# A vision tower with eight experts: the last two experts' rows are added to the output by indirect transfers as the first six are, and a few TensorE steps change order

**Profile.** One profiled execution on the slowest core, in us unless ns is written; L12 is line 12 of the kernel. 1 busy time (PEld: TensorE's weight loads), 2 busy tenths in 40 slices (PEclk: granted clock), 3 DMA queues, 4 the chain that ended last, 5 costly groups with the idle time before them and its releaser, 6 DMA issues.

```text
span 184.6 us, 4226 instructions
## 1 busy us (share of the span) xinstructions
PE 177.0 (96%) x1555; PEld 161.0 (87%) x1555; DVE 122.7 (66%) x287; ACT 111.2 (60%) x383; POOL 83.5 (45%) x79
## 2 busy tenths in 40 slices
PE   7999899999999999999899999999999999999991
PEld 2799587999988888887789899799899999999991
DVE  0765764891358777788856789889548665655653
ACT  3166892365586666668949343776955765866600
POOL 1057979495032333345541054204507558397600
PEclk9999999999999999999999999999999999999998
DMA  5999946738500000039210059998029899112314
GB/s 175 385 409 412 360 127 171 186 80 281 175 4 0 0 4 0 5 93 366 71 75 25 0 205 271 360 384 282 2 54 389 256 321 379 36 21 25 89 63 131
DMA packets 18657, 30.79 MB, mean 167 GB/s; under 512 B 1794, under 2 KB 14242, under 8 KB 18545
## 3 DMA queue, kind: packets, MB, share of 16 engines
q1 hardware_dynamic: 17278, 28.77, 46.6%
q0 software_dynamic: 672, 0.59, 2.5%
q10 hardware_dynamic: 688, 1.18, 1.8%
HBM read 26.31 MB, written 1.80 MB: 152 GB/s over the span
## 4 chain that ended last, share of the span: by engine, by line
PE 77%; ACT 7%; DVE 5%; DMA 4%; POOL 3%; issue 2%; SPq 1%; DVEq 1%; ACTq 0%
PE bank L1364 15%; PE bank L1104 14%; PE bank L1380 12%; PE bank L1205 8%; PE bank L1078 6%; PE bank L1185 4%; ACT e_sb L548 4%; PE bank L1168 4%; PE bank L1244 4%; DMA patches_sb<-patches 4%; PE bank L1156 3%; PE bank L1391 1%; POOL wv_lo L385 1%; PE bank L1151 1%; PE bank L1061 1%
## 5 line engine op out<-in xcount | busy, mean ns | idle before, releaser
L548 ACT ACTIVATE e_sb<-bank,neg_max 111x111 f32<-111x111 f32 (+1 forms) x96 | 31.7, 355 | 13.2 <-DVE neg_max L757 13.2
L403 POOL TENSOR_TENSOR e_sb<-e_sb,row_inv 111x444 f32<-111x444 f32 (+1 forms) x24 | 20.1, 844 | 35.7 <-DVE row_inv L776 35.7
L1364 PE MATMUL bank<-xe_sb,w 128*128 128x93 f32 x256 | 29.7, 274 | 0.0
L1364 PEld LDWEIGHTS bank<-xe_sb,w 128*128 128x128 f32 x256 | 29.2, 192 | 0.0
L435 POOL TENSOR_TENSOR w_lo<-w,w_hi 128x1024 fp32r<-128x1024 f32 x8 | 21.6, 2700 | 10.4 <-ACT w_hi L611 10.4
L611 ACT ACTIVATE w_hi<-w 128x1024 fp32r<-128x1024 f32 x16 | 16.1, 1051 | 9.7 <-PE bank L1380 9.7
L1104 PE MATMUL bank<-lnT_hi,w_hi 128*128 128x296 f32 x64 | 20.7, 324 | 0.2 <-DVE kT_sb L790 0.2
L548 ACT ACTIVATION_READ_ACCUMULATOR e_sb<-bank,neg_max 111x1 f32 (+1 forms) x96 | 20.9, 218 | 0.0
L1104 PE MATMUL bank<-lnT_hi,wqk_lo 128*128 128x296 f32 x64 | 19.2, 299 | 0.0
L1104 PE MATMUL bank<-lnT_lo,w_hi 128*128 128x296 f32 x64 | 19.0, 298 | 0.0
L655 ACT ACTIVATE bank<-bank,b_sb 128x93 f32<-128x93 f32 x64 | 15.8, 313 | 5.4 <-PE bank L1364 5.4
(11 more groups left out here) (166 smaller groups left out, 450.1 us busy)
## 6 DMA issues: line engine op xcount, KB each, us to landing
w<-w SPq DMA_DIRECT2D x16, 1024.0 KB, 7.4
patches_sb<-patches SPq DMA_DIRECT2D x3, 384.0 KB, 6.6
w_raw<-wv SPq DMA_DIRECT2D x1, 1024.0 KB, 9.4
w_raw<-wq SPq DMA_DIRECT2D x1, 1024.0 KB, 12.1
w_raw<-wk SPq DMA_DIRECT2D x1, 1024.0 KB, 15.1
wo_sb<-wo SPq DMA_DIRECT2D x1, 1024.0 KB, 17.4
patches_sb<-patches SPq DMA_DIRECT2D x4, 192.0 KB, 5.2
wT_sb<-wT ACTq DMA_DIRECT2D x2, 384.0 KB, 5.0
```

The lines of the kernel that those rows point to most:

```text
L403: pool.tensor_tensor(e, e, row_inv[0:n, g % 2, b, :].unsqueeze(2).to_broadcast([n, 4, n]), ALU.mult).then_inc(norm_ready, 1)
L548: act.activation(e_sb[0:n, g % 2, b, j, 0:n], score_bank(g, b)[0:n, j * W3:j * W3 + n], ACT.Exp, bias=neg_max[0:n, g % 2, b, j:j + 1], acc ...
L1364: last = mm(bank[UP_BANKS[q]][:, k * CAP:(k + 1) * CAP], w1_sb[e][:, c, hc * 128:(hc + 1) * 128], xe_sb[:, c, e, :], start=c == 0, stop=c ...
```

**Starting point.**

- time, median of 3 (range): 186.75 us (186.14 to 186.97)
- profiled execution: its time / its span: 186.42 us / 184.6 us
- PE (TensorE) busy: 177.0 us, 96%
- DVE (VectorE) busy: 122.7 us, 66%
- ACT (ScalarE) busy: 111.2 us, 60%
- POOL (GpSimd) busy: 83.5 us, 45%
- chain that ended last: PE / ACT / DVE / DMA: 77% / 7% / 5% / 4%
- granted TensorE clock, mean: 0.996

**Reference program.**

```python
h = tok(x)                                   # 16 images x 37 tokens = 592 rows of 256
h = h + attn(layernorm(h))                   # 16 heads, band, softmax, Wo
# mixture of experts on layernorm(h):
gates = softmax(x_flat @ router_w + router_b)          # 8 experts, two chosen for a token
pos = cumsum(expert_mask, axis=0) - 1                  # place in the expert, capacity 93
buf[e, pos] = x_flat                                   # dispatch
out = gelu(buf @ w1 + b1) @ w2 + b2                    # each expert on its 93 rows
y = einsum('ned,ne->nd', out[e_idx, pos], gates * valid)
return h + y
```

**Change tried.** All eight experts' rows are added by indirect transfers, directly to the output, which has 96 spare rows at its end for empty places and holds `h` beforehand. The transposes of the one-hot matrices, `combine`, the load of `sums`, the last additions and the stores go. In attention steps 8 and 9 the two halves of the transposes are issued apart, with VectorE's copies and maxima ordered to match; value unit 1 comes ahead of a transpose; `route(4)` comes ahead of `count(3)`, and half of `dispatch(3)` ahead of `count(4)`.

```diff
-NEAR = 2
-FAR = EXPERTS - NEAR
...
+        SPLIT_STEPS = (WO_STEP - 2, WO_STEP - 1)
...
             for t in range(NT):
-                set_sums(t)
+                set_out(t)
...
-            sp.wait_ge(y_added, 16 * FAR)
-            for i, (t, m, s, n) in enumerate(OUT_PARTS):
-                sp.dma_start(h_sb[0:n, t:t + m, :], sums[s:s + m * n, :].rearrange("(m p) n -> p m n", p=n))\
...
-            sp.wait_ge(out_sent, 16 * len(OUT_PARTS))
+            sp.wait_ge(out_set, 16 * NT)
+            sp.wait_ge(y_added, 16 * EXPERTS)
...
-                pool.indirect_dma_start(sums[:, :], bass.IndirectOffsetOnAxis(ap=row_at[:, e:e + 1], axis=0),
+                pool.indirect_dma_start(out[:, :], bass.IndirectOffsetOnAxis(ap=row_at[:, e:e + 1], axis=0),
                                         y_sb[:, e % 2, :], None, compute_op=ALU.add).then_inc(y_added, 16)
...
             for e in range(2, EXPERTS):
                 add_y(e - 2)
                 low_w2(e)
+            add_y(EXPERTS - 2)
+            add_y(EXPERTS - 1)
...
-            copy_pT(0)
...
-                if e == 0:
-                    copy_pT(1)
...
-                    for half in range(2):
-                        act.activation(pT_sb[:, half, 512:TOKENS],
...
-                    if early_max(step + 1):
+                    if step in SPLIT_STEPS:
+                        copy_eT(step - 1, (0,))
+                        inverse_sums(step, 0)
+                        if step + 1 == WO_STEP:
+                            low_oT(step - 2)
+                        row_max(step + 1, 0)
+                        copy_eT(step - 1, (1,))
+                        if step + 1 < WO_STEP:
+                            low_oT(step - 2)
+                        inverse_sums(step, 1)
+                    elif early_max(step + 1):
...
-                if e >= FAR:
-                    i = e - FAR
-                    dve.wait_ge(y_gated, e + 1)
-                    dve.tensor_copy(y_hi[:, i, :], y_sb[0:CAP, e % 2, :]).then_inc(y_hi_ready, 1)
...
-            for i, (t, m, s, n) in enumerate(OUT_PARTS):
-                dve.wait_ge(sums_in[i], 16)
-                dve.wait_ge(y_final, i + 1)
-                dve.tensor_tensor(h_sb[0:n, t:t + m, :], h_sb[0:n, t:t + m, :],
...
             project_v(0)
+            project_v(1)
             transpose_ln(NT - 2)
-            project_v(1)
+            project_v(2)
             transpose_ln(NT - 1)
-            for u in range(2, len(V_ORDER)):
+            for u in range(3, len(V_ORDER)):
                 project_v(u)
...
-                    pe.transpose(bank[GATE_BANKS[half]][0:CAP, TAIL_AT:TAIL_AT + n],
-                                 p_sb[0:n, NT - 1, FAR + half, :].bitcast(f32), ident[0:n, 0:n]).then_inc(gate_mm, 1)
+                    last.then_inc(gate_mm, 1)
...
                 scores(step)
+                if step - 1 in SPLIT_STEPS:
+                    transpose_e(step - 2, (1,))
                 if step:
                     project_qk(late_unit(step, 0))
...
+                if step in SPLIT_STEPS[1:]:
+                    transpose_e(step - 1, (0,))
                 if step >= 2:
                     weigh_v(step - 2)
                 project_qk(late_unit(step, 1))
-                if step >= 1:
+                if step == SPLIT_STEPS[0]:
+                    transpose_e(step - 1, (0,))
+                elif step >= 1 and step not in SPLIT_STEPS:
                     transpose_e(step - 1)
...
+            route(4)
             count(3)
-            route(4)
             dispatch(2)
+            dispatch(3, (0,))
             count(4)
-            dispatch(3)
+            dispatch(3, (1,))
             dispatch(4)
-            pe.wait_ge(oT_lo_ready, NG)
-            transpose_p(0)
...
                 if e == 1:
-                    pe.wait_ge(pT_ready, NEAR)
+                    pe.wait_ge(oT_lo_ready, NG)
...
             up(0)
-            transpose_p(1)
             up(1)
...
-            for e in range(FAR, EXPERTS):
-                combine(e)
...
-    sums = nc.dram_tensor("sums", (TOKENS + ROWS, D), mybir.dt.float32, kind="Internal").ap()
+    out = nc.dram_tensor("out", (TOKENS + ROWS, D), mybir.dt.float32, kind="ExternalOutput").ap()
```

More of the change, by code:

```diff
@@ L41, with build @@
 C_ID, C_EPS, C_TRI, C_ONE, C_SLOT, C_EXP, C_ML, C_MR, C_TOK, C_SPARE, C_END = 0, 128, 136, 264, 392, 488, 496, 608, 720, 730, 736
-NEAR = 2
-FAR = EXPERTS - NEAR
 ROWS = 96
 PARTS = 2 * EXPERTS + 2
-def build(nc, patches, wT, emb, consts, wq, wk, wv, bqk, bv, wo, bo, rw, rb, w1, b1, w2, b2, sums, out):
+def build(nc, patches, wT, emb, consts, wq, wk, wv, bqk, bv, wo, bo, rw, rb, w1, b1, w2, b2, out):
     f32, f32r, bf16, u32 = mybir.dt.float32, mybir.dt.float32r, mybir.dt.bfloat16, mybir.dt.uint32
@@ L104, in build @@
         p_sb = sb("p_sb", [128, NT, EXPERTS, CAP], f32r, r_qk)
-        pT_sb = sb("pT_sb", [CAP, NEAR, TOKENS], f32r, r_qk + 4 * PAIRS * TOKENS)
         e_sb = sb("e_sb", [W3, 2, 2, 4, W3], f32, r_e)
@@ L115, in build @@
         y_sb = sb("y_sb", [ROWS, 2, D], f32, y_at)
-        y_hi = sb("y_hi", [CAP, NEAR, D], f32r, y_at + 4 * 2 * D)
-        y_lo = sb("y_lo", [CAP, NEAR, D], f32r, y_at + 4 * (2 + NEAR) * D)
         hidden_hi = sb("hidden_hi", [128, 2, HC, CAP], f32r, y_at + 4 * 6 * D)
@@ L203, in build @@
         expert_in = [sem(f"expert_in{e}") for e in range(EXPERTS)]
-        out_sent = sem("out_sent")
-        sums_set, y_added = sems("sums_set y_added")
-        sums_in = [sem(f"sums_in{i}") for i in range(3)]
+        out_set, y_added = sems("out_set y_added")
         v_grouped, wT_hi_ready, wT_lo_ready, split_hi_ready, split_lo0_ready, split_lo_ready = sems(
@@ L211, in build @@
         (patch_mm, ln_T, v_mm, qk_mm, scores_mm, e_T, pv_mm, wo_mm, router_mm, count_mm, dispatch_mm, gate_mm,
-         gate_T, p_T, up_mm, down_mm, y_final) = sems(
+         gate_T, up_mm, down_mm) = sems(
             "patch_mm ln_T v_mm qk_mm scores_mm e_T pv_mm wo_mm router_mm count_mm dispatch_mm gate_mm "
-            "gate_T p_T up_mm down_mm y_final")
+            "gate_T up_mm down_mm")
         warm_mm = sem("warm_mm")
         rb_zero, rb_high_ready, rb_low_ready, rb_ready = sems("rb_zero rb_high_ready rb_low_ready rb_ready")
-        (h_ready, std_ready, lnT_hi_ready, lnT_ready, qk0_ready, exp_ready, oT_ready, pT_ready, gate_exp_ready,
+        (h_ready, std_ready, lnT_hi_ready, lnT_ready, qk0_ready, exp_ready, oT_ready, gate_exp_ready,
          xe0_ready, gate_rows_ready, gelu_table, gelu_ready) = sems(
-            "h_ready std_ready lnT_hi_ready lnT_ready qk0_ready exp_ready oT_ready pT_ready gate_exp_ready "
+            "h_ready std_ready lnT_hi_ready lnT_ready qk0_ready exp_ready oT_ready gate_exp_ready "
             "xe0_ready gate_rows_ready gelu_table gelu_ready")
@@ L225, in build @@
          slot_ready, p_ready, shifted_ready, gate_sum_ready, gate_inv_ready, gates_ready, gate_hi_ready,
-         gate_lo_ready, xe1_ready, slot_gate_hi_ready, slot_gate_ready, hidden_hi_ready, hidden_ready,
-         y_hi_ready, y_ready, out_ready) = sems(
+         gate_lo_ready, xe1_ready, slot_gate_hi_ready, slot_gate_ready, hidden_hi_ready, hidden_ready) = sems(
             "zeros_ready wo_hi_ready oT_lo_ready bf_ready stats_ready mv_ready rstd_ready ln_ready lnT_lo_ready w_hi_ready v_ready qk1_ready "
@@ L230, in build @@
             "slot_ready p_ready shifted_ready gate_sum_ready gate_inv_ready gates_ready gate_hi_ready "
-            "gate_lo_ready xe1_ready slot_gate_hi_ready slot_gate_ready hidden_hi_ready hidden_ready "
-            "y_hi_ready y_ready out_ready")
+            "gate_lo_ready xe1_ready slot_gate_hi_ready slot_gate_ready hidden_hi_ready hidden_ready")
         (token_no_ready, token_low_ready, token_ready, spare_ready, row_found_ready, row_at_ready, y_gated, y_blank, row_blank_ready, b2_gated) = sems(
@@ L247, in build @@
         XE_BANKS = [[0, 1], [2, 7]]
-        P_BANK, GATE_BANKS = 6, [3, 2]
-        TAIL_AT = HALF_SLOTS
+        GATE_BANKS = [3, 2]
         UP_BANKS, HIDDEN_BANKS, DOWN_BANKS = [4, 7], [0, 1], [5, 6]
@@ L276, in build @@
         WO_STEP = NG - 2
-        LOW_LAST = (WO_STEP - 3, WO_STEP - 2)
+        LOW_LAST = (WO_STEP - 3,)
+        SPLIT_STEPS = (WO_STEP - 2, WO_STEP - 1)
         W_PIECES = [(2, c, half) for half in range(2) for c in range(DC)]
@@ L289, in build @@
         WO_PIECES = 4
-        OUT_PARTS = [(0, 2, 0, 128), (2, 2, 256, 128), (4, 1, TILES[4][0], TILES[4][1])]
         def late_bank(k):
@@ L342, in _, with set_out @@
             load_expert(4)
-            def set_sums(t):
+            def set_out(t):
                 s, n = TILES[t]
                 sp.wait_ge(h2_ready, t + 1)
-                sp.dma_start(sums[s:s + n, :], h_sb[0:n, t, :]).then_inc(sums_set, 16)
+                sp.dma_start(out[s:s + n, :], h_sb[0:n, t, :]).then_inc(out_set, 16)
             for t in range(NT):
-                set_sums(t)
+                set_out(t)
```

(52 more changed lines are left out.)

**Predicted.** TensorE was taken as the bound: 0.9 us from transposes and 0.6 us from reordering end the down products 1.5 us earlier; with two serial adds the span falls 2.9 us, from 186.75 to 183.9 us (182.8 to 185.8, 8 in 10).

**Effect.** The kernel now needs 1.5% less time.

The changed kernel takes 183.93 us (median of 4, 183.82 to 184.11) against 186.86 us before (median of 4, 186.14 to 187.16): a ratio of 0.985, 95% interval 0.982 to 0.987.

A forecast was written before the change was run, and what follows sets the result against it.

The forecast's parts named there:

- The bound: From the last attention groups to the last down product, TensorE runs almost without gap; removed work advances later steps by its length.
- The transposes taken out: Eight transposes of the one-hot matrices leave TensorE's queue, 0.44 us for each four: 0.9 us gained.
- The reordered steps: Removes at most waits of 0.8 us at the softmax transposes and 0.6 us at the counts; 0.6 us counted.
- the rule of the half: At the reordered steps: half of a moved wait usually appears at the next step, so 0.6 of 1.4 us counted.
- The new end: Expert 6's add lands at 178.02, expert 7's at 181.40 us; 0.3 us to close, span 181.7 instead of 184.6.
- The way to no gain: Last two adds meet no other wait to hide in; at 5 us each the second lands at 184.6, time 187.0 us.

**Why the prediction of 183.9 us came out, though three of its terms did not.**

The time fell from 186.86 to 183.93 us. The main cause is that TensorE, which bounds the kernel, reached the last experts 2.0 us earlier by the traces, and most of that came from the reordered steps and not from the two further indirect adds: with the reordered steps alone the kernel took 184.99 us and expert 6's rows were ready 1.43 us earlier, with the indirect adds alone 185.54 us and 0.50 us (before: 186.56 us in those runs).

**The bound.** The prediction took TensorE to run almost without a gap from attention to the last down product, so that work taken out of its queue moves all later steps by its own length. The first half held: what was gained early was kept, 1.63 us at the last dispatch product and 1.99 us at expert 6's rows. "By its own length" did not.

**The transposes taken out: 0.9 us expected, 0.5 to 0.65 us measured.** The prediction counted eight transposes of the one-hot matrices, 0.44 us for each four, and that length was right; it left out two short ones of 0.07 us each. But the first four stood in a place where TensorE would have waited anyway: the up products need the dispatched rows copied from PSUM by VectorE, and with the transposes gone TensorE waited 0.4 us for that copy. Next to the kernel with the reordered steps alone, the change brought expert 6's rows 0.56 us forward: nothing from the first four, whose place the wait took, and the full length of the others. With the indirect adds alone, 0.50 us arrived at these rows, or 0.65 counted from the last dispatch product, where that trace was 0.15 us late. Work that covers a wait is worth only what it takes beyond the wait.

**The reordered steps: 0.6 us expected, 1.4 to 1.6 us measured.** The prediction took the listed waits, 0.8 us at the softmax transposes and 0.6 at the counts, for the most that a new order can give, and counted a little under half of them, on the rule that half of a moved wait usually appears at the next step. The listed waits were not the most. The transposes of an attention group, in the timeline of TensorE before, in a row and then broken by a wait:

```profile
77.17 0.94 PE L1168 MATMUL bank<-const_sb,e_sb 111*111 111x111 f32 x8
78.04 0.40 PE L1151 MATMUL bank<-maskR,maskL 64*111 64x444 bf16 x2
...
84.06 0.64 PE L1168 MATMUL bank<-const_sb,e_sb 111*111 111x111 f32 x4
85.00 0.64 PE L1168 MATMUL bank<-const_sb,e_sb 111*111 111x111 f32 x4 [0.31 <-POOL e_sb L403]
85.58 0.40 PE L1151 MATMUL bank<-maskR,maskL 64*111 64x444 bf16 x2
```

From the first transpose to the next product the eight take 0.87 us in a row (0.96 in the group behind it), and 1.52 us with a wait that is listed with 0.31: the wait cost about twice its entry. Undoing the split of the transposes in steps 8 and 9 alone cost 0.82 us between the query and key products and the second output product, although the waits that it brought back are listed with 0.3 us (for GpSimd) and 0.2 us (of the output product, for VectorE).

The value units gave 0.5 us, though the prediction gave them no term: before, the transpose of the last tile waited 0.4 us, by the profile for a GpSimd subtraction. From ScalarE's first operation on the patches to the query and key products it takes 24.00 to 24.01 us in the four traces with the new order, and 24.51 and 24.76 in the two with the old one. The counts gave 0.35 us of their 0.6, and 0.2 of that was lost again at the first up product; there the rule of the half was not far off. The value units and the counts were not run alone; their shares are read from the traces.

**The new end: 1.4 us expected, 0.3 us measured.** From expert 6's rows ready to the end of the span, the sum had 7.3 us and the trace 8.4 (before 8.7). The first add was as forecast, 0.27 us to start and 3.38 us to land. What failed is that the second add was taken to start at the landing of the first. It started 0.77 us behind it (177.54 to 178.31), and 0.76 us in two other kernels with the same end. The 0.3 us to close the program was an estimate that no row of the kernel before stands behind; by the trace the second add landed 3.4 us after its start and the span ended 0.6 us later. With its wait for the first add taken away, the second started 0.28 us after its rows and the kernel took 182.99 us; the series costs about 1 us.

**The way to no gain.** The prediction saw no gain if the last two adds took 5 us each. They did not: both landed 3.4 us after their start.

So the misjudged terms in part cancel: TensorE 0.5 us better than the 1.5 expected, the end 1.1 us worse. That leaves 2.3 us between the profiled executions; the last 0.6 us to the 2.9 between the medians is the spread of single executions, and against the 186.56 us of the later runs the gain is 2.6. The path was right, its split was wrong, and that the number was met so closely is luck.

**What to carry to other kernels.**

On an engine that is busy 96% of the time, a few waits listed with 0.2 to 0.4 us, filled by independent work, were worth more (1.57 us) than replacing the whole end of the kernel (1.02 us). A listed wait is not the bound of what its removal gives: one of 0.31 us lengthened eight transposes by 0.56 to 0.65 us. Before counting removed work as gain, look at what its place in the queue was covering: here four of the eight transposes, half of the 0.9 us, only covered the wait for a copy and gave at most 0.1 us. A chain of dependent transfers costs not only its landings but also the restart of the issuing engine after each.

**What the runs showed of the hardware.**

An indirect add of 96 rows of 1 KB, with no other transfer under way, landed 3.4 us after its start in three kernels, while GpSimd was busy with it for 1.41 us. The Trainium skill, "Perfetto Trace Analysis", section "DMA Instruction — SWDGE (GPSIMD)", says that the profiler ends such an instruction when the descriptors are written and not when the data has moved; the 1.41 us beside the 3.4 us agree with that.

At the end of the kernel GpSimd started the next add 0.76 to 0.77 us after a transfer that released it, but 0.27 to 0.28 us after a VectorE instruction that released it. Why the first is longer is not shown.

A wait of TensorE that the profile lists with 0.31 us lengthened the eight transposes around it from 0.87 or 0.96 us to 1.52 us, measured from start to start, at two places of the trace before. What the time beyond the listed wait goes into is not shown.
